# Values of the latents in seven row tiles of 128 in place of eight of 112

### Which function is being tuned?

```python
# x (8, 112, 1024), ctx_4096 (8, 375, 1024); Wq, Wo for 32 heads, Wk, Wv for 4 heads of 128
def _L0_xattn_ref(latents, context, Wq, Wk, Wv, Wo):
    hidden_states = jnp.concatenate([context, latents], axis=1)
    q = (latents @ Wq).reshape(b, q_len, N_KV_HEADS, N_GROUPS, HEAD_DIM)
    k = (hidden_states @ Wk).reshape(b, kv_len, N_KV_HEADS, HEAD_DIM)
    v = (hidden_states @ Wv).reshape(b, kv_len, N_KV_HEADS, HEAD_DIM)
    ...
    return out @ Wo
x = x + _L0_xattn_ref(_layernorm(x, axis=-1), ctx_4096, Wq, Wk, Wv, Wo)
x = x + _L0_ffn_ref(_layernorm(x, axis=-1), ...)
```

### Which lines change?

The eight units of 112 rows become seven of 128 rows, across the borders of the batches. Tiles 4, 5, 6 lie in the second buffer of `XT`, tiles 0, 1, 2 in the first. Tile 3 has rows of both, so for batches 3 and 4 ScalarE and VectorE copy its rows from the transposes' bank into a buffer of its own as well. Each tile's values belong to two batches and are stored by two transfers. Waits and the places of three row-sum steps are renumbered.

```diff
-N_UNITS = N_CTX * B + 2 * NKV + B
+N_UNITS = N_CTX * B + 2 * NKV + RT
...
-    ("kl", m, 1) for m in range(NKV)] + [("vl", (b + B // 2) % B) for b in range(B)]
+    ("kl", m, 1) for m in range(NKV)] + [("vl", r) for r in (4, 5, 6, 3, 0, 1, 2)]
...
+        def fourth_tile(l, k, n):
+            return part(FB_R, 3 * 512 + (l * NK + k) * P, n * P).rearrange("p (k n) -> p k n", k=n)
+
+        def shared_rows(u):
+
+
+            b, h = u // 2, u % 2
+            rows = slice(3 * P - 3 * SQ, SQ) if b == 3 else slice(0, 4 * P - 4 * SQ)
+            at = b * SQ + rows.start - 3 * P
+            n = rows.stop - rows.start
+            return lat_bank()[:, :, rows], [fourth_tile(l, 4 * h, 4)[:, :, at:at + n] for l in range(2)]
+
+        def latent_rows(r, l, k):
+
+
+            if r == 3:
+                return fourth_tile(l, k, 1)[:, 0, :]
+            at = r * P - HALF * (r > 3)
+            return XT[r // 4][:, l, k, at:at + P]
...
-            return v_heads(unit_bank(n)[0:SQ, :]), [VLST[g[1] % 2][0:SQ, :, l, :] for l in range(2)]
+            return v_heads(unit_bank(n)[:, :]), [VLST[(n - C_VL) % 2][:, :, l, :] for l in range(2)]
...
-                    b = g[1]
+                    row, i = g[1] * P, n - C_VL
                     if n == N_UNITS - 1:
                         next_blocks(0)
                     sp.wait_ge(s_ev, n + 1)
-                    sp.dma_start(v_d[:, b, 0:SQ, 6 * D:8 * D].rearrange("h p c -> p h c"),
-                                 f32(part(YR, 4 * ROWS + b % 2 * HID, HID))[0:SQ, :].rearrange("p (h c) -> p h c", h=NKV)
-                                 ).then_inc(s_vlst[b % 2], 16)
+                    for b in (row // SQ, row // SQ + 1):
+                        first, end = max(row, b * SQ), min(row + P, (b + 1) * SQ)
+                        sp.dma_start(v_d[:, b, first - b * SQ:end - b * SQ, 6 * D:8 * D].rearrange("h p c -> p h c"),
+                                     f32(part(YR, 4 * ROWS + i % 2 * HID, HID))[first - row:end - row, :].rearrange(
+                                         "p (h c) -> p h c", h=NKV)).then_inc(s_vlst[i % 2], 16)
...
-                if i == 7:
+                if i == 6:
                     row_sum_hi(T4, TRAW[0], 9, N_UNITS)
...
-                    act.activation(lat_rows(0, g[1]), lat_bank(), ACT.Copy).then_inc(s_lnhi, 1)
+                    ins = act.activation(lat_rows(0, g[1]), lat_bank(), ACT.Copy)
+                    if g[1] // 2 in (3, 4):
+                        act.wait_ge(s_clo, B - 1)
+                        src, dst = shared_rows(g[1])
+                        ins = act.activation(dst[0], src, ACT.Copy)
+                    ins.then_inc(s_lnhi, 1)
...
+                    if g[1] // 2 in (3, 4):
+                        src, dst = shared_rows(g[1])
+                        dve.tensor_tensor(dst[1], src, f32(dst[0]), ALU.subtract)
...
-                    b = g[1]
+                    r = g[1]
                     pe.wait_ge(s_ev, n - N_CTX + 1)
-                    cols = slice(b % 4 * SQ, (b % 4 + 1) * SQ)
                     for k in range(NK):
-                        last = v_step(unit_bank(n)[0:SQ, :], lambda l, k: XT[b // 4][:, l, k, cols], k)
+                        last = v_step(unit_bank(n)[:, :], lambda l, k: latent_rows(r, l, k), k)
...
-                    pe.wait_ge(s_ev, C_WO - 3)
+                    pe.wait_ge(s_ev, C_WO - 2)
```

More of the change, by code:

```diff
@@ L740, in _ @@
                         sp.wait_ge(s_kst[s], FREE + 16 * (2 * B + NKV))
-                        sp.wait_ge(s_vlst[s], 16 * B // 2)
+                        sp.wait_ge(s_vlst[s], 32 * ((RT + 1 - s) // 2))
                     load_qk(0, 0, 0, 0)
@@ L1221, in _ @@
                     if i >= 2:
-                        act.wait_ge(s_vlst[i % 2], 16 * (i // 2))
+                        act.wait_ge(s_vlst[i % 2], 32 * (i // 2))
                     src, dst = lat_unit(g, n)
@@ L1309, in _ @@
             for s in range(2):
-                act.wait_ge(s_vlst[s], 16 * B // 2)
+                act.wait_ge(s_vlst[s], 32 * ((RT + 1 - s) // 2))
             with act.Fori(0, PAIRS // 2 - 1) as i:
@@ L1585, in row_sums @@
                     row_sum_lo(2, T1, R1)
-                if u == 15:
+                if u == 14:
                     row_sum_lo(3, T4, R0)
```

### Where does the old version spend its time?

One profiled execution on the slowest core, in us unless ns is written; L12 is line 12 of the kernel. 1 busy time (PEld: TensorE's weight loads), 2 busy tenths in 40 slices (PEclk: granted clock), 3 DMA queues, 4 the chain that ended last, 5 costly groups with the idle time before them and its releaser, 6 DMA issues.

```text
span 1739.1 us, 24843 instructions
## 1 busy us (share of the span) xinstructions
PE 1725.5 (99%) x8613; PEld 1518.2 (87%) x8613; DVE 964.3 (55%) x1497; ACT 699.9 (40%) x1358; POOL 945.8 (54%) x779
## 2 busy tenths in 40 slices
PE   9999999999999999999999999999999999999998
PEld 8988998889999988988998898889888988888886
DVE  3511112634344457875787588757657365555568
ACT  3221212234343457743773377337613223333332
POOL 2546452245555548874877476735534345455553
PEclk9999999999999999999999999999999999999999
DMA  9878886256768668854683377334222212121124
GB/s 291 276 264 280 276 283 225 84 157 215 225 202 267 207 198 297 281 161 140 219 255 114 129 234 246 111 98 159 81 85 85 85 37 74 55 66 49 55 78 171
DMA packets 196855, 296.31 MB, mean 170 GB/s; under 512 B 19248, under 2 KB 159024, under 8 KB 195888
## 3 DMA queue, kind: packets, MB, share of 16 engines
q1 hardware_dynamic: 196784, 295.41, 52.4%
HBM read 197.10 MB, written 98.27 MB: 170 GB/s over the span
## 4 chain that ended last, share of the span: by engine, by line
PE 82%; DMA 8%; issue 4%; POOL 4%; SPq 2%; DVE 1%; ACT 0%; POOLq 0%; DVEq 0%; ACTq 0%
PE bank L1997 25%; PE bank L1998 25%; PE bank L1999 25%; PE bank L2214 5%; DMA weight_sums_scratch<-slab_raw 3%; POOL slab_raw L924 2%; DMA slab_raw<-in_slabs 2%; DMA k_ctx_scratch<-small_region 1%; SPq L634 1%; POOL tile_region L960 1%; DMA slab_raw<-in_wkv 1%; DMA tile_region<-in_ctxT 1%; POOL small_region_unrounded L982 1%; DMA mid_region<-k_latents_scratch 0%; PE bank L2336 0%
## 5 line engine op out<-in xcount | busy, mean ns | idle before, releaser
L960 POOL TENSOR_TENSOR tile_region<-tile_region,small 128x487 f32<-128x487 f32 x224 | 220.9, 1022 | 69.5 <-DVE small L1605 69.3
L1997 PE MATMUL bank<-mid_region 128*128 128x488 f32 (+4 forms) x532 | 219.1, 412 | 1.0 <-DVE mid_region L1660 0.5
L1999 PE MATMUL bank<-mid_region 128*128 128x488 f32 (+4 forms) x532 | 199.5, 375 | 0.0
L1998 PE MATMUL bank<-mid_region 128*128 128x488 f32 (+4 forms) x496 | 185.7, 374 | 0.0
L1997 PE MATMUL bank<-mid_region,act_region 128*125 128x512 f32 (+3 forms) x448 | 174.7, 390 | 0.1
L1999 PE MATMUL bank<-mid_region,act_region 128*125 128x512 f32 (+3 forms) x448 | 174.3, 389 | 0.0
L1232 ACT ACTIVATE tile_region<-bank,small 128x487 f32<-128x487 f32 x224 | 153.5, 686 | 29.7 <-DVE small L1609 29.7
L1998 PE MATMUL bank<-mid_region,act_region 128*125 128x512 f32 (+3 forms) x418 | 162.7, 389 | 0.0
L1264 ACT ACTIVATE mid_region<-bank 125x512 fp32r<-125x512 f32 x224 | 136.5, 612 | 56.1 <-PE bank L2214 56.1
L1609 DVE TENSOR_REDUCE small<-bank 128x1 f32<-128x487 f32 x224 | 145.7, 651 | 22.8 <-PE bank L1999 22.8
L944 POOL TENSOR_TENSOR slab_split<-slab_raw,slab_split 128x512 fp32r<-128x512 f32 x64 | 87.2, 1366 | 130.0 <-ACT slab_split L1187 130.0
(11 more groups left out here) (245 smaller groups left out, 4325.3 us busy)
## 6 DMA issues: line engine op xcount, KB each, us to landing
slab_raw<-in_slabs SPq DMA_DIRECT2D x112, 256.0 KB, 3.5
q_scratch<-y_region SPq DMA_DIRECT2D x16, 1792.0 KB, 8.1
mid_region<-q_scratch SPq DMA_DIRECT2D x32, 896.0 KB, 6.9
slab_raw<-in_slabs SPq DMA_DIRECT2D x37, 512.0 KB, 3.6
weight_sums_scratch<-slab_raw SPq DMA_DIRECT2D x32, 512.0 KB, 5.4
v_scratch<-slab_split SPq DMA_DIRECT2D x8, 1536.0 KB, 8.0
slab_raw<-weight_sums_scratch SPq DMA_DIRECT2D x48, 256.0 KB, 5.0
mid_region<-v_scratch SPq DMA_DIRECT2D x32, 384.0 KB, 3.2
```

The costliest lines, as they stand in the source:

```text
L960: pool.tensor_tensor(PR[i][:, 0:KEYS], PR[i][:, 0:KEYS], rrow[:, i:i + 1].broadcast_to([P, KEYS]), ALU.mult).then_inc(s_pn, 1)
L1997: pe.matmul(out_ap, w[0], a[0], start=first, stop=False)
L1998: pe.matmul(out_ap, w[0], a[1], start=False, stop=False)
L1999: return pe.matmul(out_ap, w[1], a[0], start=False, stop=last)
```

### How long did it take before?

| | before |
|---|---|
| time, median of 3 (lowest, highest) | 1739.41 us (1738.77, 1744.84) |
| profiled execution: its own time, its span | 1740.91 us, 1739.1 us |
| TensorE busy, share of the span | 1725.5 us, 99% |
| VectorE, ScalarE, GpSimd busy | 964.3, 699.9, 945.8 us |
| granted TensorE clock, mean | 0.999 |
| TensorE's share of the chain that ended last | 82% |

### Faster or slower?

About level: a run takes 0.38% less time than it did.

| | before | after |
|---|---|---|
| time, median of 8 runs each (lowest, highest) | 1740.12 us (1738.77, 1744.84) | 1734.48 us (1732.14, 1736.38) |
| ratio, 95% interval | | 0.9962 [0.9951, 0.9973] |
| profiled execution: its time, its span | 1740.91 us, 1739.1 us | 1736.38 us, 1734.6 us |
| stretch of the value products of the latents | 44.04 us | 38.10 us |
| first to fifth product of the query stage | 9.75 us | 10.12 us |

The change takes 5.6 us, 0.3%, off the time. The two medians divide to 0.9968, which lies inside the interval of the ratio; that interval is 4.7 to 8.5 us. The profiled execution of after is the slowest of its eight, so the two pages show about 1 us less of it.

What follows compares the result with a forecast made beforehand. The prediction took TensorE to bound the kernel where the change acts: 1739.4 - 5.5 (one product) + 0.1 (border copies) + 0.7 (last store's landing) = 1734.7 us, range 1732.5 to 1737.5.

Steps and rivals of the forecast that it cites:

- One product less is 5.5 us: Value products of the latents: seven tiles in place of eight take 5.5 us off TensorE, which is busy throughout.
- Not on how many of the 128 rows a tile fills: Value products: one product's time, 5.5 us, hangs on 24 matmuls streaming 512 columns each, not on rows filled.
- The border copies cost 0 to 0.2 us: Transposes: two extra half-bank copies, 0.35 us each against 0.7 us left, cost TensorE 0 to 0.2 us.
- the term of 0.1 us: The sum's entry for the extra half-bank copies on ScalarE and VectorE, estimated to cost TensorE 0 to 0.2 us.
- The last store lands later and costs 0.7 us: Query stage start: second transfer and 14% more bytes land 0.3 to 1.5 us later; TensorE waits 0.7 us.
- The feared delay of some 6 us: Rival: later landing delays the first query products' chain through block splits queued on ScalarE, eating the saving; 1740.5 us.
- All that follows moves up with it: After the change: everything that follows is bound by TensorE too and moves up with the saving.

### Why was the prediction right, and where a step missed?

**One product less is 5.5 us: right, and the main cause.** The step was that TensorE bounds the stretch, that a product's time hangs on its 24 matmuls of 512 columns, and that one in eight goes. The stretch went from 44.04 to 38.10 us with TensorE busy throughout. With the eighth product put back and all else of the change kept, the kernel took 1739.92 us against 1740.51 for the one before, ratio 0.9997 [0.9986, 1.0007]: the gain is that product, which TensorE no longer does. With 21 matmuls taken out of the old kernel and nothing else changed, it took 4.7 us less.

**"Not on how many of the 128 rows a tile fills": off by 0.44 us.** Seven eighths of 44.04 is 38.54, and the stretch was 38.10. In the profiled execution of the old kernel a product took 5.51, 5.52, 5.56 or 5.44 us by its place in the buffer (from column 0, 112, 224 or 336 on); in the new one 5.44 at all places (5.46 the first). Loading only 112 columns in the changed kernel brought 0.34 us back. Loading 128 in the old kernel, in one trace that ran slower elsewhere too, quickened the products at column 0 (to 5.45 and 5.46 us), hardly those at 112 (5.50) and not those at 224 (5.59). So width is a part and not the whole of it, and the rest is open. The Trainium skill, "TensorE: Matmul & The Clock Gate", section "Back-to-back issue gap", has the spacing in a stream of loads and matmuls set by both, with about 131 ns for 512 columns, and gives about 216 ns for an isolated matmul of 512 columns at the full clock. The traces, which are of such streams, show 226.8 and 229.4 ns on average: that the load matters is borne out, the 131 ns is not, and the isolated figure is 5 to 6% below them.

**The border copies cost 0 to 0.2 us: right, at its low end, but not by the working.** The working set two instructions of 0.35 us one behind the other against 0.7 us of slack. They take 0.39 and 0.42 us, which would have overrun it. But ScalarE's ran beside another eviction on VectorE, so the two moved the low part by only 0.44 us; 0.29 us of slack is left before the next transposes, and the term of 0.1 us was 0.

**The last store lands later and costs 0.7 us: the wait was right, its size and its reason were not.** The step said that ScalarE's first copy of the query stage has no slack, and that a second transfer would delay it by 0.3 to 1.5 us. The fifth query product was held 0.37 us longer than before, and with ScalarE's wait moved to where it is needed it started 9.73 us behind the first in place of 10.12. But the second transfer put into the old kernel alone left it at 9.73. ScalarE's copy, released by the landing, started 8.3 to 9.5 us behind the first product in kernels with one transfer and with two, and both ends of that range are kernels with the new tiles. What set it in the changed kernel is open. The wait was not quite without a price before, either, as the step had it: at the ninth query product the old kernel stood 0.11 us behind the traces in which nothing held the fifth (19.57 against 19.45 us behind the first product), the changed one 0.49 us (19.95). The change of the wait thus cost 0.38 us, where 0.7 was forecast. The feared delay of some 6 us for the whole chain of the first query products did not come.

**"All that follows moves up with it": nearly.** From the fifth query product to the end the profiled execution of after took 0.94 us more. Executions scatter by as much: from the end of the query stage to the end of the program, the four traces with the old tiles (the old kernel, and it with one product cut short, with wider loads, with its last store in two) took 1109.1 to 1110.7 us, and the four with the new tiles 1110.4 to 1111.6. One part can be seen: early in attention, about 331 us behind the first query product, TensorE has a gap between two matmul starts of 1.1 to 1.7 us in the first four, 1.9 to 2.5 in the others. GpSimd, which TensorE waits for there, had stood for a load of output weight slabs: not at all in two of the first four and 0.5 and 0.6 us in the other two, 0.8 to 1.8 us in the four with the new tiles. In order of time, GpSimd in the changed kernel:

```profile
686.14 3.18 POOL L1004 TENSOR_TENSOR small_region_unrounded<-small_region_unrounded 128x256 f32<-128x256 f32 x4 [1.12 <-DMA small_region_unrounded<-in_slabs]
689.28 1.95 POOL L982 TENSOR_TENSOR tile_region<-tile_region,small 128x487 f32<-128x487 f32 x2
```

And before:

```profile
691.11 3.19 POOL L982 TENSOR_TENSOR small_region_unrounded<-small_region_unrounded 128x256 f32<-128x256 f32 x4
694.25 2.91 POOL L960 TENSOR_TENSOR tile_region<-tile_region,small 128x487 f32<-128x487 f32 x3
```

The same sums start with no wait before and 1.12 us late after. Why that load lands later with the new tiles was not tried.

**The sum.** Forecast: -5.5 + 0.1 + 0.7 = -4.7 us. Profiled spans: +0.13 - 5.94 + 0.37 + 0.94 = -4.50. Medians of eight runs: -5.6, with an interval of 4.7 to 8.5 us, at whose near end the forecast lies. The time of 1734.7 met 1734.48 partly because errors of some tenths of a microsecond cancelled and because the median of before over eight runs lay 0.7 us above the 1739.4 that the sum started from: so close a hit was luck, and the 5.5 us of the product was not.

### What carries over to other kernels?

On an engine that is busy without a gap, count the instructions and what each streams, not how much work it does: rows packed into full tiles save whole products, here 24 matmuls for four groups' copies of half a bank on engines that had time. When TensorE's work is cut, look at the waits that end just in time before the cut (here a store whose landing already held the fifth query product by 0.02 us); they are the first to show. Moving such a wait to the first instruction that truly needs it took the hold away here and cost nothing that the trace shows. A forecast of a microsecond or less for a landing is a guess while the same landing scatters by as much.

### What did the runs show of the hardware?

- With 512 columns streamed at a granted clock of 1.00, the time from matmul to matmul was 226.8 ns with 128 columns loaded, and 229.4 ns on average with 112, though loading took less time (174 ns in place of 188). The Trainium skill, "TensorE: Matmul & The Clock Gate", section "LDWEIGHTS (loading the stationary operand)", has the load's time go by its columns; the trace agrees in direction, 174 / 188 = 0.93 where 112 / 128 is 0.88. By that section's formula 128 columns would take 107 ns (an estimate); the 188 ns of the trace decides here. With 112 columns a product took 5.51, 5.52, 5.56 and 5.44 us at places 0, 112, 224 and 336, the same in both buffers.
- Place and width don't fix the pace. The gaps between matmul starts fall into short patterns that repeat, and the same instructions can run in more than one of them. With 112 columns at place 336 they were 227, 226, 227 ns over and over in the old kernel, and 230, 236, 228, 233 ns behind the product that was cut short: 5.44 and 5.55 us for the same 24 matmuls. What picks the pattern is open.
- One execution ran its whole query stage 2% slower, 969 matmuls in 200 us in place of 988, with the same granted clock and no wait in the trace: 270.3 us in place of 265.1 to 265.6 in the other seven. Its gaps repeated 207, 207, 206 ns where the others had mostly 199, 207, 202, 203, 202. It took 1745.56 us. Single runs of the unchanged kernel at 1744.84 and 1745.79 us lie as far above their median of 1740; no trace of them exists to show whether they have this in common.
